# Two attention blocks with experts, a state space layer and windowed attention in one kernel: the order of the units on each engine's queue comes from a table of places

## What was changed

The steps and lags are gone. A table for each of the four compute engines gives every unit of each operation its place in that engine's queue, and the loop runs over the places. The operations themselves, their waits, their banks and their buffers are the same. The queue of the DMA engine is not changed.

```diff
+PE_AT = {
+    "scores0": [10, 11, 12, 14, 15, 16, 20, 21, 22, 26, 27, 31, 32, 34, 37, 38, 39, 44, 45, 49, 51, 52, 57,
+        58, 62, 63, 67, 72, 73, 78, 81, 82],
...
+    "v": [[176, 182], [221, 228], [240, 242], [281, 282]],
+    "qk": [[172, 173, 177, 178], [224, 225, 226, 227], [237, 238, 239, 241], [275, 276, 279, 280]],
+    "turned": [[190, 191, 194, 196], [230, 231, 232, 233], [248, 249, 252, 255], [285, 286, 287, 289]],
+    "f_made": [[222], [265], [283], [304]],
+    "ga": [[223], [267], [284], [305]],
+    "w2": [[229], [270], [288], [306]],
+}
+DVE_AT = {
...
+    "normed": [[134, 135, 136, 137], [171, 172, 174, 175], [186, 189, 190, 192], [220, 221, 222, 224]],
+    "mlp": [[166], [208], [223], [241]],
...
-        CHUNK_AT = [
-            [2834, 2861, 2985, 3043, 3049, 3105, 3136, 3137, 3213, 3232, 3258, 3296, 3299, 3351,
-             3353, 3431, 3432, 3454, 3459, 3859, 3911, 3928, 4302, 4302],
...
-        UNIT_AT = [
-            [4887, 4912, 4912, 4945],
-            [6102, 6126, 6164, 6165],
-            [6479, 6502, 6564, 6610],
-            [7412, 7528, 7699, 7743],
-        ]
...
-        FF_AT = [6000, 7163, 7667, 10309]
-        FIRST_STEP, END_STEP = -2639, 11110
-
-        def placed(s, at, lag):
-
-            return [i for i, step in enumerate(at) if step + lag == s]
...
+        def placed(s, at):
+
+            return [i for i, place in enumerate(at) if place == s]
...
-        def run_steps(step):
-
-            for s in range(FIRST_STEP, END_STEP):
+        def run_steps(step, n):
+
+            for s in range(n):
                 step(s)
...
-                for _ in once(s, FF_AT[j], (182, 29, 135, 41)[j]):
+                for _ in placed(s, PE_AT["f_made"][j]):
...
-                for _ in once(s, FF_AT[j], (262, 138, 408, 460)[j]):
+                for _ in placed(s, PE_AT["w2"][j]):
...
-                for i in placed(s, UNIT_AT[j][0:2], (-55, 89, 31, 60)[j]):
+                for i in placed(s, PE_AT["v"][j]):
...
-                for u in placed(s, UNIT_AT[j], (115, 243, 252, 470)[j]):
+                for u in placed(s, PE_AT["turned"][j]):
...
-                for _ in once(s, FF_AT[j], (192, 187, 556, 388)[j]):
+                for _ in placed(s, DVE_AT["mlp"][j]):
```

More of the change, by code:

```diff
@@ L55 @@
 WARM_UP = 14
+POOL_AT = {
+    "deviation0": [0],
+    "turn": [1, 2, 3, 4, 5, 6, 7, 8, 23],
+    "weights0": [9, 10, 11, 13, 14, 15, 17, 18, 19, 21, 22, 24, 26, 28, 30, 31],
+    "zeros": [12],
+    "resid": [16],
+    "gate_rem": [20],
+    "deviation1": [[25], [49]],
+    "hid": [[27, 29, 32, 33, 34, 35, 36, 37, 38, 39, 40, 41, 42, 43, 44, 45, 46, 47, 48, 50, 51, 53, 54,
+        56], [57, 59, 60, 61, 62, 64, 65, 67, 68, 70, 71, 72, 74, 75, 78, 79, 80, 81, 82, 83, 86, 87, 88,
+        89]],
+    "rope": [52, 55, 58, 69],
+    "s_dev": [[63], [91]],
+    "skip": [[66], [95]],
+    "y_dev": [[73], [96]],
+    "rot": [[76, 77, 84, 85], [99, 100, 101, 102], [103, 104, 107, 108], [117, 120, 121, 122]],
+    "weights": [[90, 92, 93, 94], [105, 106, 109, 110], [112, 114, 115, 116], [123, 124, 125, 126]],
+    "f_dev": [[97], [111], [119], [128]],
+    "bias": [[98], [113], [118], [127]],
+}
@@ new lines @@
+ACT_AT = {
+    "xt0": [0],
+    "low": [1, 2, 3, 4, 5, 6, 7, 8],
+    "exp0": [9, 10, 12, 13, 14, 15, 20, 21, 23, 24, 26, 28, 29, 30, 33, 34, 35, 39, 40, 43, 44, 45, 48, 49,
+        50, 54, 55, 59, 62, 63, 67, 68],
+    "rqt": [11],
+    "pt": [16, 17, 19, 25, 27, 32, 36, 37, 42, 46, 47, 52, 57, 64, 66, 71],
+    "lat_exp": [18],
+    "lat_t": [22],
+    "loc": [[31], [41], [61], [74]],
+    "lat_ot": [38],
+    "gate": [[51], [79]],
+    "mixed": [[53], [85]],
+    "xt": [[56], [93]],
+    "tanh": [[58, 65, 69, 70, 72, 73, 75, 76, 77, 78, 80, 81, 82, 83, 84, 86, 87, 88, 89, 90, 91, 92, 94,
+        95], [96, 97, 98, 100, 101, 102, 103, 105, 106, 107, 108, 109, 110, 111, 115, 116, 120, 121, 122,
+        124, 125, 127, 131, 132]],
+    "exp8": [[60], [99]],
+    "s_cols": [[104], [137]],
+    "h_cols": [[112], [142], [155], [183]],
+    "square": [[113, 114, 117, 119], [145, 146, 147, 148], [156, 157, 159, 161], [185, 186, 187, 188]],
+    "v_rows": [[118, 123], [149, 150], [160, 162], [189, 190]],
+    "turned": [[126, 128, 129, 130], [151, 152, 153, 154], [168, 169, 171, 173], [193, 194, 195, 196]],
+    "exp": [[133, 134, 135, 138], [158, 163, 165, 166], [174, 175, 176, 178], [197, 198, 199, 201]],
+    "ptw": [[136, 139, 140, 141], [164, 167, 170, 172], [177, 180, 182, 184], [200, 202, 203, 204]],
+    "f_cols": [[143], [179], [191], [205]],
+    "gelu": [[144], [181], [192], [206]],
+}
@@ new lines @@
+DVE_AT = {
+    "moments0": [0],
+    "xn0": [1],
+    "angles": [2],
+    "split": [3, 5, 6, 7, 8, 9, 10, 11],
+    "pooled": [4],
+    "v0": [12],
+    "max0": [13, 14, 15, 16, 17, 18, 20, 21, 23, 24, 25, 26, 27, 28, 30, 31, 32, 33, 34, 35, 36, 38, 40, 41,
+        43, 44, 46, 50, 51, 54, 56, 58],
+    "lat_shift": [19],
+    "lat_sums": [22],
+    "lat_o": [29],
+    "remote": [37],
+    "loc": [[39], [67]],
+    "gate_in": [[42], [69]],
+    "mix": [[45], [73]],
+    "x1": [[47], [86]],
+    "xn1": [[48], [90]],
+    "turn_rows": [49],
+    "logits": [[52], [96]],
+    "rank": [[53], [97]],
+    "silu": [[55, 57, 59, 60, 61, 62, 65, 66, 68, 70, 72, 74, 75, 78, 79, 81, 82, 83, 85, 87, 89, 91, 92,
+        94], [95, 98, 99, 103, 104, 105, 107, 110, 112, 113, 115, 116, 118, 122, 125, 126, 128, 129, 132,
+        133, 139, 140, 141, 142]],
+    "w_te": [[63], [100]],
+    "added": [[[64], [71], [77], [80], [84], [88], [93], [101]], [[108], [109], [120], [121], [130], [138],
+        [143], [147]]],
+    "masks": [76],
+    "s_moments": [[102], [148]],
+    "s_xn": [[106], [150]],
+    "s_rows": [[111], [157]],
+    "s_turn": [[114], [159]],
+    "x3": [[117], [161]],
+    "y_in": [[119], [163]],
+    "parts": [[123, 124, 127, 131], [167, 168, 169, 170], [177, 178, 181, 182], [213, 215, 217, 219]],
+    "normed": [[134, 135, 136, 137], [171, 172, 174, 175], [186, 189, 190, 192], [220, 221, 222, 224]],
+    "max": [[144, 145, 149, 153], [176, 179, 184, 185], [196, 199, 200, 205], [225, 226, 229, 230]],
+    "sums": [[146, 151, 152, 154], [180, 183, 187, 191], [201, 203, 204, 206], [227, 228, 231, 233]],
+    "ot": [[155, 156, 158, 160], [188, 193, 194, 195], [207, 210, 211, 212], [234, 235, 236, 237]],
+    "y_mid": [[162], [197], [214], [238]],
+    "f_moments": [[164], [198], [216], [239]],
+    "f_xn": [[165], [202], [218], [240]],
+    "mlp": [[166], [208], [223], [241]],
+    "y_out": [[173], [209], [232], [242]],
+}
@@ L542, in front @@
             def front(s):
-                for _ in once(s, START_AT, -304):
+                for _ in placed(s, POOL_AT["deviation0"]):
                     inverse_deviation(0, NT)
@@ L586, in front @@
                                         ALU.mult).then_inc(m_hid, 1)
-                for i in placed(s, [SSM_AT[0] + 16 * i for i in range(4)], -263):
+                for i in placed(s, POOL_AT["rope"]):
                     if i == 0:
@@ L658, in step @@
                 rear(s)
-            run_steps(step)
+            run_steps(step, places(POOL_AT))
         @block.scalar
@@ L761, in front @@
                            ps[:, 1:3, :].rearrange("p a b -> p (a b)")).then_inc(l_pt, 1)
-                for _ in once(s, POOLED_AT, 257):
+                for _ in placed(s, ACT_AT["lat_ot"]):
                     act.wait_ge(l_back, 1)
@@ L855, in rear @@
                 for h in range(NH):
-                    for _ in once(s, SSM_AT[h], (85, -47)[h]):
+                    for _ in placed(s, ACT_AT["s_cols"][h]):
                         act.wait_ge(s_made, h + 1)
@@ L883, in step @@
                 rear(s)
-            run_steps(step)
+            run_steps(step, places(ACT_AT))
         @block.tensor
@@ L964, in tail @@
                 b = 4 * h
-                for _ in once(s, TAIL_AT[h], (-78, -253)[h]):
+                for _ in placed(s, PE_AT["loc_back"][h]):
                     pe.wait_ge(a_out, TT * (h + 1))
@@ L974, in tail @@
                     last.then_inc(a_back, 1)
-                for _ in once(s, TAIL_AT[h], (87, -5)[h]):
+                for _ in placed(s, PE_AT["mixed"][h]):
                     pe.wait_ge(mixed_ready, h + 1)
@@ L980, in tail @@
                     last.then_inc(mixed_made, 1)
-                for _ in once(s, TAIL_AT[h], (144, 68)[h]):
+                for _ in placed(s, PE_AT["proj"][h]):
                     pe.wait_ge(mixed_t, h + 1)
@@ L988, in tail @@
                     last.then_inc(a_proj, 1)
-                for _ in once(s, TAIL_AT[h], (200, 456)[h]):
+                for _ in placed(s, PE_AT["xt"][h]):
                     pe.wait_ge(xn_ready[1 + h], 1)
@@ L997, in experts @@
                 xt_h = xt[:, h * TH:(h + 1) * TH]
-                for _ in once(s, CHUNK_AT[h][0], (-7, -362)[h]):
+                for _ in placed(s, PE_AT["logits"][h]):
                     if h == 0:
@@ L1011, in experts @@
```

(67 more changed lines are left out.)

195 lines of the change are left out of this document (104 added, 91 removed), and 2 rows, old and new, of the table CHUNK_AT.

## The program it belongs to

```
x: [8, 512, 128], one [512, 128] per core
x = x + local_and_pooled_attention(layernorm(x))   # 16 heads of 8, window 128, plus 64 pooled tokens, gated
x = x + experts(layernorm(x))                      # 8 experts, inner 352, all computed, top 2 weighted
x = x + state_space(layernorm(x))                  # 64 states, turned by powers of one eigenvalue
y = layernorm(x)
for layer in 0, 1:                                 # 8 heads of 64, windows of 64 tokens with the one before
    y = y + windowed_attention(shift(y)) @ wo      # l2 norm and rotary tables on q and k
    y = y + (a * gelu(g)) @ w2                     # a, g = layernorm(shift(y)) @ w1
out = x + y
```

## The kernel as it stood

| | |
|---|---|
| time, median of 3 runs | 355.25 us (355.06 to 355.87) |
| span of the profiled execution, slowest core | 353.2 us |
| spans of the eight cores | 344.9 to 353.2 us |
| TensorE busy | 278.3 us (79%) |
| VectorE busy | 203.3 us (58%) |
| ScalarE busy | 155.7 us (44%) |
| GpSimd busy | 150.7 us (43%) |

### One profiled run, no edit

The page is one execution under the profiler, slowest core; times in us unless marked ns, Lnnn a source line. Parts: engine busy times, 40 slices in busy tenths (PEclk is TensorE's granted clock), DMA queues, the critical chain, the costliest instruction groups (busy, mean ns, idle before and its releaser), DMA issues. The chain is left out here.

```text
span 353.2 us, 5194 instructions; the slowest of 8 cores (344.9 to 353.2 us)
## 1 busy us (share of the span) xinstructions
PE 278.3 (79%) x1685; PEld 199.9 (57%) x1685; DVE 203.3 (58%) x599; ACT 155.7 (44%) x437; POOL 150.7 (43%) x241
## 2 busy tenths in 40 slices
PE   6888689998999986999688877058669787678655
PEld 2444466766678865884577743035448664457533
DVE  2388943476547543767975516935962436953221
ACT  1345355443544342445367154045453753534422
POOL 2898764623364576574536312302330605202220
PEclk9699555556899998999999969758957999656976
DMA  4389851000000000000100002000100002000000
GB/s 120 53 264 335 289 123 27 0 2 0 0 2 4 0 1 2 0 0 3 30 1 2 2 0 59 1 0 0 31 3 0 2 3 59 1 0 15 3 0 15
DMA packets 10699, 12.79 MB, mean 36 GB/s; under 512 B 4464, under 2 KB 8624, under 8 KB 10288
## 3 DMA queue, kind: packets, MB, share of 16 engines
q1 hardware_dynamic: 10672, 12.47, 12.4%
HBM read 10.63 MB, written 0.26 MB: 31 GB/s over the span
## 5 line engine op out<-in xcount | busy, mean ns | idle before, releaser
L585 POOL TENSOR_TENSOR low<-low,wqk 128x256 f32<-128x256 f32 (+1 forms) x48 | 34.7, 730 | 31.7 <-DVE low L1536 23.5
L614 POOL TENSOR_TENSOR qr<-rope_a,rope_b 128x512 f32<-128x512 f32 x16 | 20.3, 1266 | 44.2 <-DVE ss L1724 44.2
L621 POOL TENSOR_TENSOR rings<-rings,wmax 128x512 f32<-128x512 f32 x16 | 16.7, 1045 | 47.8 <-DVE wmax L1757 47.6
L1536 DVE SCALAR_TENSOR_TENSOR low<-low,ps 128x256 f32<-128x256 f32 (+1 forms) x48 | 19.8, 417 | 28.9 <-ACT wqk L732 28.7
L731 ACT ACTIVATE low<-ps 128x256 f32<-128x256 f32 (+1 forms) x48 | 18.4, 383 | 40.6 <-PE ps L1020 27.0
L1019 PE MATMUL ps<-xt,gate_w 128*128 128x256 f32 (+1 forms) x96 | 31.1, 407 | 6.2 <-DVE low L1536 6.1
L503 POOL TENSOR_TENSOR rings<-rings,key_before 128x512 f32<-128x512 f32 x16 | 20.3, 1270 | 25.8 <-ACT rings L696 23.6
L1314 PE MATMUL ps<-ident,qr 128*128 128x128 f32 x64 | 15.2, 384 | 19.1 <-DVE qr L1735 10.7
L1020 PE MATMUL ps<-xt,up_w 128*128 128x256 f32 (+1 forms) x96 | 29.9, 395 | 0.0
L823 ACT ACTIVATE rings<-ps,wmax 128x128 f32<-128x128 f32 x64 | 22.6, 369 | 15.7 <-DVE wmax L1750 15.7
L1032 PE MATMUL ps<-down_w,low 128*128 128x128 f32 (+1 forms) x192 | 29.1, 285 | 0.5 <-POOL low L585 0.5
(11 more groups left out here) (256 smaller groups left out, 636.4 us busy)
## 6 DMA issues: line engine op xcount, KB each, us to landing
down_w<-in_down_w SPq DMA_DIRECT2D x1, 1536.0 KB, 18.0
wqkv<-in_wqkv SPq DMA_DIRECT2D x2, 768.0 KB, 13.3
vte<-vt SPq DMA_DIRECT2D x12, 128.0 KB, 2.3
gate_w<-in_gate_w SPq DMA_DIRECT2D x1, 1408.0 KB, 12.9
up_w<-in_up_w SPq DMA_DIRECT2D x1, 1408.0 KB, 16.5
w<-in_w SPq DMA_DIRECT2D x2, 341.0 KB, 8.9
wqk<-in_wqk SPq DMA_DIRECT2D x1, 512.0 KB, 5.1
wo<-in_wo SPq DMA_DIRECT2D x2, 256.0 KB, 13.6
```

The costliest lines, as they stand in the source:

```text
L585: G.tensor_tensor(hid[0:n, k % 2, :], sil[0:n, k % 2, :], up[0:n, k % 2, :], ALU.mult).then_inc(m_hid, 1)
L614: G.tensor_tensor(qr[:, u, :], rope_a[u % 2][:], rope_b[u % 2][:], ALU.add).then_inc(d["rot"], 1)
L1536: V.scalar_tensor_tensor(sil[0:n, k % 2, :], sil[0:n, k % 2, :], 1.0, ps[0:n, k % 2, 0:TH], ALU.add, ALU.mult).then_inc(m_silu, 1)
```

## Measured

The edit saved 3.2% of the run time.

The kernel takes 0.9678 of the time before, with a 95% interval of 0.9632 to 0.9724: a median of 346.27 us over five runs (342.04 to 349.66) against 355.06 us.

A forecast was written before the change was run, and what follows sets the result against it. The prediction took TensorE, the busiest engine, as the limit from 40 to 80 us and a chain through all engines from 200 to 240 us. Sum: 355.25 - 0.8 + 0.3 - 2 = 352.75 us; predicted 352.8, range 346 to 359.5.

The forecast's parts named there:

- The step that failed: Whole kernel: the change only permutes units within each queue, so it can only win idle time or lose it.
- no order wins more than about 2 us between 40 and 80 us: Stage from 40 to 80 us: TensorE is busy 37.82 of 40 us at clock 0.50, capping any win there.
- The win of 0.8 us from the value projection ahead of the feed-forward transposes: Stage from 200 to 240 us: value projection moves into a TensorE wait, gate products start earlier; about 0.8 us won.
- The loss of 0.3 us where the third transposes pass the second feed-forward product: Near 313 us: product and fourth transposes follow the third, ending at 318.41 instead of 318.12 us; costs 0.3 us.
- The guess of 2 us for attention and experts: Attention and expert stages, 30 to 195 us: more swaps than were followed; a guessed win of 2 us.
- The other moves of the last two layers, counted as 0: Last two layers: the other compared moves are of similar size to the 0.3 us loss, with both signs; counted as 0.
- The rival: Expert chain: a unit set too early holds up those behind, some 0.1 us in each of 48 chunks; 360 us; slower 0.37.

## Looking back

### Why the prediction was wrong

The measured outcome, 3.2% faster, has two causes. The larger is the granted clock of TensorE: the cores of the kernel before spend 120.3 us at the lower level, those of the changed kernel 88.4 us, and at 0.264 us for each us that is 8.4 of the 13.7 us by which the mean core became shorter (the half-clock time is a core's time at the lower of two levels, 2 x (1 - mean granted clock) x span). The other 5.2 us are order at an equal clock. The largest piece found is the spread of GpSimd's rotary tables: put back alone, they cost 3.7 us at an equal clock. The first 43 units of TensorE, with those of the other engines beside them, cost 3.0 us when put back; such losses do not add up to the 5.2 us, as one wait can take the place of another. Shown: with the first part of all queues, most of the attention, put back, the half-clock time rose to 110.2 us and the mean core from 336.0 to 343.7 us; with the tables alone put back, the kernel took 349.6 us and the half-clock time stayed at 89.6 us. The split itself comes from a line through many cores, with slopes of 0.20 to 0.36 in the single kernels, and is good to 1 or 2 us; no run changed the clock alone.

The prediction was 352.8 us with a range of 346 to 359.5; 0.9678 of the 355.06 us before is 343.6 us.

**The step that failed** is the first: that a new order "can only win idle time or lose it", and with it the bound that no order wins more than about 2 us between 40 and 80 us, since TensorE is busy 37.82 of 40 us there. That takes the clock, 0.50, for a property of the stage. It is not. The attention, from its first to its last maximum, took 66.0 us before and 60.9 us after (medians of eight cores). In a kernel whose attention stood as before (only the rotary tables were spread), one core took 67.8 us at a clock of 0.57 with TensorE busy for 62.3 us, and another 59.8 us at 0.74, busy for 52.9 us. So busy time itself was to be won, some 5 us in the attention, which holds the stretch where I had capped the win at 2. The spread from core to core was to be seen in the profile before: its eight cores ran one program, at clocks of 0.813 to 0.856, and its spans of 344.9 to 353.2 us mostly followed them. It was not the attention alone: in the mean of the eight cores of each profile the half-clock time went from 49.4 to 33.5 us there and from 58.0 to 43.5 us behind the last expert product, where the time went from 165.0 to 160.2 us.

The Trainium skill, page "TensorE: Matmul & The Clock Gate", section "What's actually happening", says that the throttled state is the default and that activity releases it. The runs agree in part: the order of the same matmuls moved the half-clock time from 120.3 to 88.4 us. But cores that run one program differ, and with the 17th to 21st pair of the attention put back, a core had TensorE busy for 23.79 of 24 us at 0.50. The same page, section "Terms", puts the penalty at half of the throttled time, which would make an estimate of 16 us for 31.9 us; the cores show 0.264 us for each us, 8.4 us, and the measurement decides. That the rest is hidden behind waits for other engines is likely, but no run shows it.

**The win of 0.8 us from the value projection ahead of the feed-forward transposes** was right at its place: the gate products begin 0.05 us after their input, and began 0.84 us after it. What it is worth at the end of the kernel no run shows.

**The loss of 0.3 us where the third transposes pass the second feed-forward product** had the right order of events and the wrong durations. From the end of the copies to the end of the fourth transposes it was to take 5.11 us, with 4.82 us before; it took 2.55 us (304.54 to 307.09), since the product ran in 1.50 us instead of 2.93 and the transposes in 0.60 instead of 1.09. Again a duration was carried over that held at one clock.

**The guess of 2 us for attention and experts** was a number without a row behind it, and too small even at an equal clock. The page's slices do not show GpSimd as a limit, but its queue between 128.35 and 133.92 us did: three rotary tables (L535 to L538) in a row, 5.6 us, while expert products (L585) waited behind them. From the timeline of the kernel before:

```profile
127.54 0.72 POOL L585 TENSOR_TENSOR low<-low,wqk 128x256 f32<-128x256 f32 x1 [0.91 <-DVE low L1536]
128.35 0.38 POOL L535 TENSOR_SCALAR row_qk_s<-row_qk_s 128x64 f32<-128x64 f32 x1
...
133.10 0.86 POOL L538 TENSOR_TENSOR rope_s<-qr,row_qk_s 128x128 f32<-128x128 f32 x2
133.92 1.40 POOL L585 TENSOR_TENSOR low<-low,wqk 128x256 f32<-128x256 f32 x2
```

In the changed kernel the stretch from the 19th to the 31st expert chunk took 19.8 us instead of 25.0, and 23.9 with the tables put back. The same move alone in the order before won nothing (355.5 us): GpSimd's next expert product waited 4.20 us for VectorE instead. I had not looked at the order of GpSimd's queue at all.

**The other moves of the last two layers, counted as 0**, were worth about 1.4 us at an equal clock, and 1.7 us more by the clock: with that part put back the mean core took 339.1 instead of 336.0 us.

**The rival**, a unit set too early that holds up the expert chain, 0.1 us in each chunk, did not come: the chain became shorter, from 91.2 to 89.4 us between the last maximum of the attention and the last expert product.

What stays open: why the new front, the attention up to the first expert chunk, is granted the higher clock for longer. Its early part, up to about the 16th pair of heads, alone in the order before gives 10 us of the half-clock time, the block of pairs 17 to 21 behind it alone gives 14 us, and taking either of them out of the new order costs under 3 us; all of the front taken out costs 22 us. The part behind the block was not taken out alone, and the whole new front was not tried alone. What of the moves in the expert stage frees the chain, beside the tables, was not parted either.

### What to carry to other kernels

Before a stretch is called bound by TensorE, read its granted clock, and hold cores of one program with different clocks against each other: if they differ in span, the durations of that stretch are not constants, and a change of order can move them. Judge a reordering by span and clock of all cores, not by the time alone, and split the two before giving a cause. A long unit on an engine with much idle time can still be the limit where a short chain passes through its queue; look for what stands between two links of the chain, and be ready to find that a second wait takes its place, as here, until more than one unit is moved.

### What the runs showed of the hardware

- The clock of TensorE, and so the time of a core, differs between cores that run one program in one execution: 0.813 to 0.856 and 344.9 to 353.2 us before, 0.833 to 0.902 and 332.2 to 346.8 us with the rotary tables put back.
- TensorE can stay at the lower level through stretches in which it is busy without a break: 23.79 of 24 us at 0.50.
- The same twelve matmuls of 128 x 128 in f32 took 2.93 us at the lower and 1.50 us at the higher level. Over the whole kernel a microsecond at the lower level went with only 0.264 us of span, and with 0.29 us in the attention.
- A third clock, 0.812, stands in two of the eleven profiles: on two cores for 74 us each with the whole front put back, and on two cores for 3.3 us each with the early front alone new.
